# Two graph layers over eight batches: a hardware loop with barriers, or all batches written out in one block

### What does this kernel compute?

```python
def layer0(x, adj):                                   # 8 heads of 32
    nx = _ln(x, ln1_g, ln1_b)
    q, k, v = heads(nx @ wq + bq), heads(nx @ wk + bk), heads(nx @ wv + bv)
    bias = jnp.where(adj > 0, 0.1 * adj * adj, -jnp.inf)[:, None]
    attn = jax.nn.softmax(q @ k.T / np.sqrt(32) + bias, axis=-1)
    x1 = x + ((attn @ v) @ wo + bo)
    return x1 + gelu(_ln(x1, ln2_g, ln2_b) @ w1 + b1) @ w2 + b2

def layer1(adj, hid):                                 # labels 1..4
    mask = (adj[None] == labels[:, None, None, None])
    weight = mask / (jnp.sum(mask, axis=-1, keepdims=True) + 1e-8)
    agg = jnp.einsum('dbmn,bnh->bmdh', weight, hid).reshape(B, N, 4 * 256)
    out = relu(agg @ Wd.T + bd)
    r = sigmoid(out @ Wri.T + bri + hid @ Wrh.T + brh)
    z = sigmoid(out @ Wzi.T + bzi + hid @ Wzh.T + bzh)
    n = tanh(out @ Wni.T + bni + r * (hid @ Wnh.T + bnh))
    out = (1 - z) * n + z * hid
    return (out - mean) / jnp.sqrt(var + 1e-5) * gamma + beta

return layer1(adj, layer0(x, adj))
```

### What was edited?

All eight batches are written out in one block; the loop, its barriers and the clearing of semaphores are gone, and every wait counts on over the batches. The two forms of the second layer add the same totals to each semaphore, the form for one label in larger steps. TensorE, ScalarE and VectorE each read the flag and branch; GpSimd and the sync queue have one code for both forms. In the heads the order becomes keys and queries of a half, then the values of that half; keys go to `R0` and `R1`, queries to `V` and `M`, values to all four. The first two row tiles of `adj` of the next batch are loaded as soon as the last masks are made. In front of the second layer's end ScalarE puts a norm's evictions ahead of the last tanh, and VectorE splits the first half ahead of the last two gates. The last batch projects no heads.

```diff
-    KQ = [(which, blk, m) for blk in range(NBLK) for which in "kq" for m in range(KD)]
+    KQ = [[(which, blk, m) for which in "kq" for m in range(KD)] for blk in range(NBLK)]
+    VT = [range(4 * blk, 4 * blk + 4) for blk in range(NBLK)]
...
-        for which, blk, m in KQ:
-            plan.add((which, blk, m), f"R{m % 2}")
-        for t in range(TT):
-            plan.add(("v", t), "VM"[t % 2])
+        for blk in range(NBLK):
+            for which, _, m in KQ[blk]:
+                plan.add((which, blk, m), ("R0", "R1")[m] if which == "k" else "VM"[m])
+            for t in VT[blk]:
+                plan.add(("v", t), ("R0", "R1", "V", "M")[t % 4])
...
+        def masks_made(b, NL, n):
+            if n == 0:
+                return TT * LABELS * b + 1
+            return TT * LABELS * b + LABELS // NL * (n + 1)
...
         def pe_heads(pe, p):
-            for key in KQ:
-                ...
-            for t in range(TT):
-                ...
-            for t in (TT - 2, TT - 1):
-                p.free_of(pe, ("v", t))
+            for blk in range(NBLK):
+                for key in KQ[blk]:
+                    ...
+                for t in VT[blk]:
+                    ...
...
+            if b + 1 < NBATCH:
+                act_affine1(act, heads[b + 1], 0)
+            gate(TT - 2)
+            candidate(TT - 2)
+            gate(TT - 1)
+            if b + 1 < NBATCH:
+                act_affine1(act, heads[b + 1], 1)
+            candidate(TT - 1)
+            if b + 1 < NBATCH:
+                act_heads(act, heads[b + 1])
...
+            edge_square(dve, b + 1, 0)
+            dense(TT // 2 - 1)
+            last_moments(TT // 2 - 2)
+            dve_split1(dve, heads[b + 1], link, 0)
+            gru(TT - 2)
+            dve_normalise1(dve, heads[b + 1], b + 1, 1)
+            gru(TT - 1)
+            last_norm(TT // 2 - 2)
+            dve_split1(dve, heads[b + 1], link, 1)
+            dve_kq_low(dve, heads[b + 1], b + 1, 0)
+            last_moments(TT // 2 - 1)
+            dve_kq_low(dve, heads[b + 1], b + 1, 1)
+            last_norm(TT // 2 - 1)
...
+        def label_flag(eng, b):
+            first[b].free_of(eng, ("peak",))
+            return eng.value_load(many[0:1, b % 2:b % 2 + 1], min_val=0, max_val=1)
...
-        with nc.Fori(0, NBATCH) as b:
-            nc.sync.sem_clear(span(batch_sems))
-            nc.all_engine_barrier()
...
             @block.sync
+                sync_heads(sp, start, 0)
+                sp.dma_start(adj_i[:, 1, :], rows_of(0)[1]).then_inc(adj_in[1], 16)
+                load_queries(sp, 1)
+                for b in range(NBATCH):
+                    ...
+                    for t in range(2, TT):
+                        sp.wait_ge(mask_ready, TT * LABELS * b + LABELS * (t - 1))
+                        sp.dma_start(adj_i[:, t % 2, :].rearrange("p (n m) -> p n m", m=P), adjt_b[t]).then_inc(adj_in[t % 2], 16)
+                    if b + 1 < NBATCH:
+                        for t in range(2):
+                            sp.wait_ge(mask_ready, TT * LABELS * b + LABELS * (TT - 1 + t))
+                            sp.dma_start(adj_i[:, t, :], rows_of(b + 1)[t]).then_inc(adj_in[t], 16)
+                    for t in range(TT - 2):
+                        store_rows(t)
+                    if b + 1 < NBATCH:
+                        sync_heads(sp, heads[b + 1], b + 1)
+                    for t in (TT - 2, TT - 1):
+                        store_rows(t)
+                    if b + 1 < NBATCH:
+                        load_queries(sp, 1)
...
             @block.tensor
                         if c == 2:
-                            pe_hid(pe, plan, 0)
-            has_many = nc.values_load(many[0:1, 0:1], min_val=0, max_val=1)
-            with nc.If(has_many > 0):
-                second_layer(every_label, LABELS, b_next, adjt_b, out_b, pool_steps, dve_steps)
-            with nc.Else():
-                second_layer(one_label, 1, b_next, adjt_b, out_b, pool_steps, dve_steps)
+                            pe_hid(pe, p, 0)
+                            flag = label_flag(pe, b)
+                    with pe.If(flag < 1):
+                        pe_second(pe, one_label[b], one, b)
+                    with pe.Else():
+                        pe_second(pe, every_label[b], every, b)
```

More of the change, by code:

```diff
@@ L23, with __init__, add @@
 class Plan:
[L29 to L34, removed]
-        if split:
[L36 to L42, removed]
+    def __init__(self, before=None):
+        self.place = dict(before.place) if before else {}
+        self.uses = dict(before.uses) if before else {}
+        self.splits = dict(before.splits) if before else {}
+        self.n_splits = before.n_splits if before else 0
+    def add(self, key, unit, split=False, weight=1):
+        self.uses[unit] = self.uses.get(unit, 0) + weight
+        self.place[key] = (unit, self.uses[unit], weight)
+        if split:
+            self.splits[key] = self.n_splits
+            self.n_splits += 1
     def use(self, full, free, unit_at):
@@ L67, in free_sem, with weight @@
         return self.free[self.place[key][0]]
+    def weight(self, key):
+        return self.place[key][2]
     def room(self, key):
@@ L85, in gated_graph_layers @@
     KA = LABELS * KD
+    PAIRS = LABELS // 2
     SLOTS = TT * HEADS
@@ L143, in plan_second_layer @@
                 plan.add(("n", t), "M")
[L146 to L152, removed]
+    heads, first, every_label, one_label = [Plan()], [], [], []
+    plan_heads(heads[0])
+    for b in range(NBATCH):
+        first.append(Plan(heads[b]))
+        plan_first_layer(first[b])
+        every_label.append(Plan(first[b]))
+        plan_second_layer(every_label[b], LABELS)
+        one_label.append(Plan(first[b]))
+        plan_second_layer(one_label[b], 1)
+        assert every_label[b].uses == one_label[b].uses and every_label[b].n_splits == one_label[b].n_splits
+        heads.append(Plan(every_label[b]))
+        plan_heads(heads[b + 1])
     ctx = ExitStack()
@@ L316, in gated_graph_layers @@
         w_step = sem("w_step")
-        for p_ in (start, plan, every_label, one_label):
+        for p_ in (*heads, *first, *every_label, *one_label):
             p_.use(full, free, unit_at)
@@ L333, in load_queries, with store_queries @@
                              q_d[part, :, t * P:(t + 1) * P].rearrange("(h d) s -> d h s", d=HD)).then_inc(qs_in[t % 2], 16)
-        def store_queries(sp, blk):
+        def store_queries(sp, p, blk):
+            for m in range(KD):
+                p.free_of(sp, ("q", blk, m))
             for m in range(KD):
@@ L418, in dve_split1, with dve_kq_low @@
                       act_t[:, LO, k, blk * 512:(blk + 1) * 512])
-        def dve_kq_low(dve, p, blk):
-            for key in KQ[len(KQ) // NBLK * blk:len(KQ) // NBLK * (blk + 1)]:
+        def dve_kq_low(dve, p, b, blk):
+            for i, key in enumerate(KQ[blk]):
                 which, _, m = key
[L424 to L427, removed]
+                side = "qk".index(which)
+                dve.wait_ge(kq_hi, 8 * b + 4 * blk + i + 1)
+                dve.scalar_tensor_tensor(qk_parts[:, side, blk, m, LO, :], p.room(key)[:, 0:512], col["b" + which][:, m:m + 1],
+                                         qk_parts[:, side, blk, m, HI, :].bitcast(F32), ALU.add,
                                          ALU.subtract).then_inc(p.free_sem(key), 1)
@@ L853, in gated_graph_layers @@
-        start_steps, start_pool_steps = [0], [0]
+            for blk in range(NBLK):
+                for key in KQ[blk]:
+                    which, _, m = key
+                    p.unit_clear(pe, key)
+                    for k in range(KD):
+                        pe.wait_ge(split_done, p.splits["z1", blk, k] + 1)
+                        ins = mm3(pe, p.room(key)[:, 0:512], parts(w_at[which], k, slice(m * P, (m + 1) * P)),
+                                  parts(act_t, k, slice(blk * 512, (blk + 1) * 512)), k == 0, k == KD - 1)
+                    ins.then_inc(p.full_sem(key), 1)
+                for t in VT[blk]:
+                    key = ("v", t)
+                    p.unit_clear(pe, key)
+                    bias_rows(pe, p.room(key)[:, 0:D], "v")
+                    for k in range(KD):
+                        ins = mm3(pe, p.room(key)[:, 0:D], parts(act_t, k, slice(t * P, (t + 1) * P)), parts(w_at["v"], k), False,
+                                  k == KD - 1)
+                    ins.then_inc(p.full_sem(key), 1)
@@ new lines, in gated_graph_layers, with __init__, act_second, scale_agg @@
+        class Form:
+            def __init__(self, labels):
+                self.NL = labels
+                self.TOGETHER = min(labels, 2)
+                self.GROUPS = labels // self.TOGETHER
+                self.NK = self.TOGETHER * KD
+                self.AHEAD = 1 if self.GROUPS == 2 else 2
+                self.LATER = 0 if self.GROUPS == 2 else 1
+                self.SETS = LABELS // labels
```

(248 more changed lines are left out.)

794 lines of the change are left out of this document (270 added, 524 removed).

### What did one profiled run look like?

One profiled execution on the slowest core, in us unless ns is written; L12 is line 12 of the kernel. 1 busy time (PEld: TensorE's weight loads), 2 busy tenths in 40 slices (PEclk: granted clock), 3 DMA queues, 4 the chain that ended last, 5 costly groups with the idle time before them and its releaser, 6 DMA issues. The chain is left out here.

```text
span 2646.2 us, 57618 instructions
## 1 busy us (share of the span) xinstructions
PE 2325.0 (88%) x21632; PEld 1913.7 (72%) x21632; DVE 1736.4 (66%) x3818; ACT 1397.3 (53%) x2648; POOL 921.8 (35%) x1104
## 2 busy tenths in 40 slices
PE   3899879998799987998979989799888998889988
PEld 2678867787677875778857788577876778767786
DVE  5786448864488645885558755587556874568644
ACT  3785237842388324883248723586226862368523
POOL 1341244412444134431344314342153421534215
PEclk9999999999899998999989999899998999989999
DMA  7312232122411224112241211413114121231213
GB/s 247 99 51 97 62 98 66 52 97 61 121 57 37 97 65 117 58 60 79 60 131 57 103 37 46 131 57 115 45 38 131 54 108 57 56 100 56 105 57 86
DMA packets 185513, 214.96 MB, mean 81 GB/s; under 512 B 14025, under 2 KB 151762, under 8 KB 182866
## 3 DMA queue, kind: packets, MB, share of 16 engines
q1 hardware_dynamic: 185170, 210.45, 25.8%
HBM read 150.62 MB, written 31.46 MB: 69 GB/s over the span
## 5 line engine op out<-in xcount | busy, mean ns | idle before, releaser
L1179 DVE CUSTOM_DVE_ANT_0 psum<-psum,bias 128x1024 f32<-128x1024 f32 x512 | 629.2, 1230 | 279.9 <-PE psum L1265 278.3
L1274 PE MATMUL psum<-ident,prob 128*128 128x128 f32 x4096 | 570.9, 284 | 15.0 <-DVE pt L1206 11.2
L1098 ACT ACTIVATE prob<-psum,negmax 128x1024 f32<-128x1024 f32 x512 | 570.2, 1114 | 17.1 <-DVE negmax L1179 15.6
L1274 PEld LDWEIGHTS psum<-ident,prob 128*128 128x128 f32 x4096 | 453.6, 143 | 123.7 <-issue 122.0
L1109 ACT ACTIVATE pt<-psum 128x512 f32<-128x512 f32 x640 | 369.2, 596 | 221.4 <-PE psum L1274 221.2
L1265 PE MATMUL psum<-late_or_stacks 96*128 96x512 f32 x1024 | 378.4, 454 | 81.0 <-PEq L995 60.7
L1287 PE MATMUL psum<-pt,vtok 128*32 128x128 f32 x8192 | 328.2, 278 | 26.9 <-ACT pt L1109 15.5
L1287 PEld LDWEIGHTS psum<-pt,vtok 128*32 128x32 f32 x8192 | 195.1, 109 | 205.1 <-issue 181.2
L436 ACT ACTIVATE tmp<-psum,cols 128x256 f32<-128x256 f32 (+1 forms) x388 | 199.2, 527 | 234.5 <-PE psum L456 115.4
L379 POOL TENSOR_SCALAR bias<-adj_i 128x1024 f32<-128x1024 int32 x65 | 243.8, 3750 | 187.0 <-DMA adj_i<-in_adj 157.3
L1206 DVE COPY pt<-psum 128x512 f32<-128x512 f32 x384 | 263.7, 687 | 10.2 <-PE psum L1274 10.2
(11 more groups left out here) (137 smaller groups left out, 4870.9 us busy)
## 6 DMA issues: line engine op xcount, KB each, us to landing
late_or_stacks<-late_weights SPq DMA_DIRECT2D x16, 2560.0 KB, 12.1
adj_i<-in_adj SPq DMA_DIRECT2D x65, 512.0 KB, 4.3
adj_i<-in_adj_t SPq DMA_DIRECT2D x64, 512.0 KB, 4.1
late_or_stacks<-qk_parts SPq DMA_DIRECT2D x216, 128.0 KB, 2.4
late_or_stacks<-q_parts SPq DMA_DIRECT2D x195, 128.0 KB, 2.7
q_parts<-qk_parts SPq DMA_DIRECT2D x34, 512.0 KB, 3.9
xin<-in_x SPq DMA_DIRECT2D x9, 1024.0 KB, 5.2
out_y<-x SPq DMA_DIRECT2D x64, 128.0 KB, 1.7
```

What stands on the lines that cost most here:

```text
L1098: act.activation(prob[:, s % 2, :], plan.room(("s", s)), ACT.Exp, bias=negmax[:, s:s + 1], scale=-1.0, accum_out=rowsum[:, s:s + 1]).then_ ...
L1179: dve.tensor_tensor_reduce(plan.room(("s", s)), plan.room(("s", s)), bias[:, t % 2, :], -1.0, BIG, ALU.add, ALU.min, negmax[:, s:s + 1]).t ...
L1274: ins = pe.transpose(plan.room(("t", s, i))[:, k * P:(k + 1) * P], prob[:, s % 2, (4 * i + k) * P:(4 * i + k + 1) * P], ident[:, :])
```

### What were the times without the change?

| what | value |
|---|---|
| time, median of 3 runs | 2647.76 us (2647.07 to 2649.71) |
| the profiled execution | 2648.01 us, span 2646.2 us |
| TensorE matmul busy | 2325.0 us, 88% of the span |
| VectorE, ScalarE, GpSimd busy | 66%, 53%, 35% |
| mean DMA rate | 81 GB/s |

### What happened to the run time?

Run time went down by 4.5%.

The changed kernel takes 2529.8 us (2525.26 to 2531.66, four runs) against 2647.41 us in the same runs: a ratio of 0.9553, with a 95% interval of 0.9537 to 0.957. The profiled execution has a span of 2527.0 us, 119.2 us under that of before.

A forecast was written before the change was run, and what follows sets the result against it. The prediction took TensorE (88% busy) to bound the stages, with its idle time at the two stage borders of each batch able to fall. 40 + 35 + 20 + 5 = 100 us off 2647.8 gave 2545 us, between 2515 and 2580.

The forecast's parts named there:

- the border between the layers: Ahead of the first aggregation, where TensorE idled some 6.4 us a batch: 5 us a batch saved, 40 us in all.
- the border between batches: Ahead of the scores: 3 us from the barrier, the rest from adj's early row block; 5 us at seven borders, 35 us.
- the start's 5 us: At the kernel's start: removing the barriers there was to give 5 us more.
- the end: After the last batch's last candidate: no heads projected for a batch that does not come, some 20 us saved.
- the forecast wait for the third mask: At the layer border: a new wait, as the third mask's load goes out only after the second mask is made.
- the 9 us that were estimated: Behind the last tile's candidate: tanh, blend, norm and store were estimated to need about 9 us.
- The slower side: At 16 borders: three engines' branches stall for instructions about 14 us more than the barriers did, giving 2770 us; chance 0.04.

### Why was the prediction right, and where its terms were not?

The forecast was 2545 us, within 2515 to 2580; the time is 2529.8 us, faster as forecast, by 118 us and not by 100. Its mechanism, idle time of TensorE at the two stage borders, was right, but not each of its terms: the border between the layers was forecast at 40 us and gave 62 with the aggregation behind it, the border between batches came near its 35 us for partly other reasons, and the start's 5 us did not come.

**The main cause.** Before, TensorE entered the second layer by a serial chain: its last matmul, a barrier that waits about 2.0 us for GpSimd's last rows, 0.6 us for the label flag, and then a taken branch of 3.4 to 3.9 us over the code of the unused form. That left TensorE idle for 6.1 to 6.6 us a batch, 51.0 us in all; after the change it is 5.3 us. From the last score to the last aggregation, eight batches together, the kernel took 935.0 us before and 873.1 us after: 62 of the 118 us (the border between batches and the scores gave 40 more, the end 17). With barriers put back into the straight code it took 891.8 us there, with the taken branch put back alone 878.6 us, since TensorE's queue ran on while its sequencer branched, and with both 934.7 us, with 47.9 us idle ahead of the aggregation. So it is chiefly not the barrier or the branch by itself, but that the barrier leaves nothing behind which the branch can hide. In the whole kernel the barriers alone made 2556.0 us of 2529.8 and both together 2590.3 us; the branch alone measured 2524.2 us, but that kernel has no jump at the end of a batch in return, which gave back what the branch cost.

The Trainium skill, in "Runtime: NRT & Kernel Launch", section "Instruction fetch mechanics", says that a taken branch out of the prefetched window has to fetch its target by DMA before execution goes on, and gives this as a reason to unroll. The trace agrees with that rule: 3.3 to 3.9 us for the branch that is taken, 0.07 to 0.09 us for the one that falls through.

**The border between the layers, forecast at 5 us a batch, was 6.8, and 1.0 us more inside the stage.** The step was mis-sized twice. It left 1 to 2 us for the branch and the flag, and the fall-through branch costs under 0.1 us, with the flag read hidden. And it put the clock at nothing. Before, the first matmuls behind the idle stretch ran at the lower level; after the change the stage has a stretch at the lower level at the first border only, behind the forecast wait for the third mask. The windows of the two traces at the first border, before and then after (window, length, busy us of TensorE, its weight loads, VectorE, ScalarE and GpSimd, granted clock, DMA share, GB/s):

```profile
287.00:290.00 3.00, 1.77 (x8) 1.80 (x9) 0.69 (x1) 0.00 (x0) 0.00 (x0) 0.50 0.55 148
...
290.00:293.00 3.00, 3.00 (x17) 3.00 (x17) 1.02 (x2) 0.41 (x2) 0.00 (x0) 0.54 0.68 194
```

Over all borders 16 of the 62 us saved between the last score and the last aggregation are matmul work that went faster, with 65 us at the lower level before and 7 us after. The forecast wait for the third mask is there at two of the eight borders, with 0.99 us each (at the first one its load goes out at 284.22 and the mask starts at 288.55); the other idle stretch of nearly 1 us in this place, a wait for ScalarE, was there before too (0.7 to 0.8 us).

**The border between batches, forecast at 5 us, was 4.3 us and 1.3 us in the scores behind it, for reasons partly other than given.** That the 24 copies on one queue stay, and that projecting the heads half by half brings little, was right: with the old projection the kernel took 2533.5 us, not told apart, and TensorE only waited inside the heads in place of waiting for the queries. The first score followed the queries' issue by 6.0 us before and by 2.4 us now; of these 3.6 us the forecast had 3 and put them down to the barrier. With barriers put back it is 3.8 us, so that 1.4 us are the barrier. The other 2.2 us went with the loop: its own taken branch, 3.6 to 3.8 us on TensorE, which starts right after that barrier lets go, and a second barrier behind it; the loop was not put back alone. Two terms were missing. The new order of the last gates lets the copies start 2.2 us sooner (putting the old order back cost 12 us in all). And the copies became slower: the second twelve take 10.2 us in place of 9.0, and 8.8 us in the kernel whose TensorE has no jump over the unused form at that time. These two pull against each other, so that the sum came near the forecast is partly luck. That the jump slows the copies is shown by that run and, with barriers in both, by 8.9 against 10.2 us; that its instruction fetch is what gets in their way is only argued. What fits it: at the first border the two instruction queues move four packets during these copies with the jump and two without. That the early load of the row block brings the 1.3 us in the scores is read from VectorE's vanished waits, 0.6 to 2.3 us at six of seven borders, and was not tried alone.

**The end, forecast at 20 us, was 17.** The last batch no longer projects heads that nobody uses, but the tail behind the last candidate is 16.9 us (2510.11 to the end at 2527.0), not the 9 us that were estimated: GpSimd scales two finished tiles and blends two more, one after the other, from 2511.40 to 2519.06, before the last norm. The stage reaches that candidate some 4 us sooner, which makes up for part of it.

**The start, forecast at 5 us, gave nothing (72.9 to 73.5 us).** The step that failed priced the start's barriers like those in the loop. No far branch of TensorE stands there: the trace has the loop's first barrier at 71.2 to 71.6 us, all within the landing of the first queries.

**The slower side** needed some 14 us of stalls at each of 16 borders in the long straight code. The likely form stands first, so that one branch falls through, and the taken one, 4.5 to 5.3 us, ends inside the 11 to 13 us that TensorE waits for the queries anyway.

### What carries over to other kernels?

Read the sequencer's lines at a stage border, not only the engine's idle time: a barrier, a flag read and a taken branch in a row cost their sum (2.0, 0.6 and 3.8 us here), while a branch that the sequencer reaches with matmuls still queued is partly free. So read the flag early and keep work queued ahead of the branch. Where a barrier has to stay, put the likely form where the branch falls through: that was worth 34 us here (2556.0 against 2590.3 us). Without a barrier the two orders were not told apart, as the jump that moved to the end of the batch slowed the copies beside it. Count the clock with the idle time: matmuls behind a long wait ran at the lower level. A faster engine that ends in front of a DMA chain only turns work into waiting; what moves the border is what lets the chain start sooner, as with the order of the last gates (12 us).

### What was not expected of the hardware?

- TensorE's taken branches, over the code of a whole form or back to the loop's start, last 3.3 to 3.9 us at the layer border and at the loop's end. The one at the end of the heads lasts 4.5 to 5.5 us where it starts with the second twelve key copies and 3.7 to 4.4 us where it starts 5 to 7 us behind them.
- A short record of a branch can hide a stall: VectorE's at the layer border is recorded at under 0.1 us, and its next instruction starts 2.8 to 4.0 us later; behind the loop's branch ScalarE's and VectorE's start 2.5 to 3.3 us later.
- The sequencer can start such a branch about 2 us ahead of the end of the matmuls queued before it: 3.3 to 3.9 us of branch showed as 1.2 to 1.8 us of idle time.
- A barrier of five engines lets go within about 0.2 us of the last one's drain (283.4 to 283.6 us); what it costs is the waiting for that last engine.
- Twelve copies of keys on the sync queue took 8.8 us without and 10.2 us with such a branch of TensorE beside them.
